# TensorE's eight semaphore increments moved from the matmul to a drain instruction behind it

## The chip, the core and the metric

The program runs on one core of one Trainium2 chip. The metric is device microseconds of one execution: 4861.47 us in the median of three runs (4859.7 to 4867.23). Five engines with queues of their own work on it: TensorE (PE, its weight loads PEld), VectorE (DVE), ScalarE (ACT), GpSimd (POOL) and SyncE (SP), which only issues DMAs. They order their work by semaphores: a counter that one engine raises and another waits for.

## What is computed

Two graph layers on 12,500 nodes of 128 features and 212,500 edges, sorted by their destination:

```python
h = relu(layernorm(x))
msg = relu(h[src] + edge_attr)                    # per edge
z = (1 + eps) * h + segment_sum(msg, dst)         # per node
x = x + relu(z @ W1 + b1) @ W2 + b2
h = relu(layernorm(x))
bf = exp(-128 * (dist[:, None] - mu) ** 2)        # per edge, 128 wide
bf = ssp(ssp(bf @ W1 + b1) @ W2 + b2)             # ssp(v) = softplus(v) - log 2
msg = h[src] * edge_attr * bf * cutoff(dist)
x = x + ssp(segment_prod(msg, dst) @ W3 + b3)
```

All matmuls are in fp32, except a one-hot count and a spread of distances in bf16.

## The kernel before

The edges are padded to 416 batches of 512 (four columns of 128). The program has five parts, one after the other: layernorm of the nodes, **stage 0** (`edges_0`, the sum over edges, and beside it the filter network of the second layer), the two node products, **stage 1** (`edges_1`, the product over edges) and the last product. `pipeline` runs a stage: every engine has its own program of the same steps `s`, and in step `s` it does one batch of each of several phases, each phase at a lag (`live(s, 3, NB)` is batch `s - 3`). The steps run in a loop of four steps a turn, and the counts that are waited for are computed in registers (`wait`, line 53). The order within a step is the order in which the lines stand.

**The gathers.** GpSimd fetches the rows `h[src]` with four indirect DMAs a batch (L335 in stage 0, L370 in stage 1) into one of four buffers; it waits for the list of indices and for the buffer of four batches ago to have been read.

**TensorE in a step of stage 0**, in order: one matmul that spreads the distances over 128 rows (L559, semaphore `spread`, read by ScalarE); the first filter product (L565, `z1_done`, ScalarE); the second (L571, `z2_done`, ScalarE); four transposes of the edge features (L534, `e_turned`, VectorE and SyncE); four transposes of the message and the window sum (L534 and L585, four matmuls on a one-hot; `win0`, VectorE). An fp32 matmul shows as two records, as in "x2" and "x8".

**TensorE in a step of stage 1**: eight transposes of the gathered and masked rows (L534, `h_turned`, VectorE); four transposes of the scan (L534, `scan_turned`, ScalarE); four fp32 matmuls that pick each node's product (L634) and four in bf16 that count (L639, `win1`, ScalarE). VectorE's step is a one-hot (L861), the window update (L871, a drain of VectorE's own at L872, L873), two products (L888, L889) and a scan (L893).

The helper `turn` issues four transposes and returns the last, so that a semaphore can be hung on it:

```python
def turn(out_bank, tile_of):
    for t in range(T):
        last = nc.tensor.transpose(out_bank[:, t * P:(t + 1) * P], tile_of(t), ident[:])
    return last
```

Of the kernel before, what the change touches and what calls it, by code (L numbers as in the profile page):

```python
# [30 lines left out]
P = 128  # L31
# [9 lines left out]
PARTS = 3  # L41
# [33 lines left out]
def program(nc, x_rows, x_cols, src_t, dst_t, prev_t, next_t, dst_rows, base, dist_t, dist_rows,  # L75
# [16 lines left out]
    with ExitStack() as ctx:  # L92
# [3 lines left out]
        def sem(name):  # L96
            return ctx.enter_context(nc.semaphore(name))

        def sems(name, n):
# [3 lines left out]
        bank = [ctx.enter_context(nc.psum_tensor(f"bank{i}", [P, B], F32)) for i in range(8)]  # L103
# [5 lines left out]
        ones_bf = sb("ones_bf", [P, P], BF16)  # L109
# [4 lines left out]
        w01, w02, w11, w12, w13 = (sb(n, [P, P]) for n in ("w01", "w02", "w11", "w12", "w13"))  # L114
# [16 lines left out]
        eb = [sb(f"edges{i}", [P, B]) for i in range(4)]  # L131
        mb = [sb(f"message{i}", [P, B]) for i in range(2)]
        hot = [sb(f"hot{i}", [P, B]) for i in range(2)]
        parts = [sb(f"dist_parts{i}", [PARTS, B], BF16) for i in range(4)]
        bf = [sb(f"basis{i}", [P, B]) for i in range(2)]
# [3 lines left out]
        a1 = [sb(f"hidden{i}", [P, B]) for i in range(2)]  # L139
        fo = [sb(f"filtered{i}", [P, B]) for i in range(2)]  # L140

        rest_rows, start_rows = mb, [sb(f"start_rows{i}", [P, B]) for i in range(2)]
        rest, start = bf + y1, a1 + y2
        by_node = y1 + y2
        scan, scan_rows = fo, [sb(f"scan_rows{i}", [P, B]) for i in range(2)]
# [50 lines left out]
        added, hot0, relu0, turned0, win0, acc0 = (sem(n) for n in (  # L196
            "added", "hot0", "relu0", "turned0", "win0", "acc0"))
        spread, squared, basis = sem("spread"), sem("squared"), sem("basis")
        z1_done, z2_done, exp_pair, cap_pair, log_pair, ssp1, ssp2 = (sem(n) for n in (
            "z1_done", "z2_done", "exp_pair", "cap_pair", "log_pair", "ssp1", "ssp2"))  # L200
        e_turned, filtered = sem("e_turned"), sem("filtered")
# [3 lines left out]
        masked, h_turned, start_done, rest_done, scanned = (sem(n) for n in (  # L205
            "masked", "h_turned", "start_done", "rest_done", "scanned"))
# [18 lines left out]
        def in_edge_order(tile):  # L225

            return tile[:].rearrange("f (p t) -> f t p", t=T)
# [301 lines left out]
        @block.tensor  # L529
        def _(pe):  # L530
# [6 lines that stand above are left out]
            def turn_a(s, u):  # L537
                k = u % 2
                wait(pe, a_norm, s + 1)
                wait(pe, a_acc, s - 3)  # L540
                turn(bank[u], lambda t: mb[k][:, t * P:(t + 1) * P]).then_inc(a_turned, 1)

            pe.wait_ge(first_in, FIRST)
            pipeline(pe, NG, 0, turn_a)


            pe.wait_ge(bad_ready, 1)
            bad = cut_start
            for c in range(T):
                last = nc.tensor.matmul(bank[4 + c][0:1, 0:CH], ones[:, 0:1], bad[:, c * CH:(c + 1) * CH],  # L550
                                        start=True, stop=True)
            last.then_inc(bad_sum, 1)

            def edges_0(s, u):
                if live(s, 0, NB):

                    wait(pe, dist_in[u], fills(s, u, 4, 16))
                    wait(pe, squared, s)
                    nc.tensor.matmul(bank[7][:], ones_bf[0:PARTS, :], parts[u][:], start=True, stop=True).then_inc(spread, 1)  # L559
                if live(s, 1, NB):  # L560

                    b, k = s - 1, (u - 1) % 2
                    wait(pe, basis, b + 1)
                    wait(pe, ssp1, b - 1)
                    nc.tensor.matmul(bank[k][:], w11[:], bf[k][:], start=True, stop=True).then_inc(z1_done, 1)  # L565
                if live(s, 3, NB):

                    b, k = s - 3, (u - 3) % 2
                    wait(pe, ssp1, b + 1)
                    wait(pe, ssp2, b - 1)  # L570
                    nc.tensor.matmul(bank[2 + k][:], w12[:], a1[k][:], start=True, stop=True).then_inc(z2_done, 1)  # L571
                if live(s, 4, NB):
                    b, r = s - 4, u % 4
                    wait(pe, e_in[r], fills(b, r, 4, 16))
                    wait(pe, filtered, b)
                    turn(bank[4], lambda t: eb[r][:, t * P:(t + 1) * P]).then_inc(e_turned, 1)
                if live(s, 2, NB):

                    b, k = s - 2, u % 2
                    wait(pe, relu0, b + 1)  # L580
                    wait(pe, acc0, b)
                    turn(bank[5], lambda t: mb[k][:, t * P:(t + 1) * P])
                    wait(pe, hot0, b + 1)
                    for t in range(T):
                        last = nc.tensor.matmul(bank[6][:, k * P:(k + 1) * P], mb[k][:, t * P:(t + 1) * P],  # L585
                                                hot[k][:, t * P:(t + 1) * P], start=(t == 0), stop=(t == T - 1))
                    last.then_inc(win0, 1)

            pe.wait_ge(bad_read, 1)
            pe.wait_ge(a_acc, NG)  # L590
            pipeline(pe, NB, 4, edges_0)

            def mlp_0(s, u):
                if live(s, 0, NG):
                    k = u % 2
                    wait(pe, b_relu, s - 1)
                    nc.tensor.matmul(bank[k][:], w01[:], acc[:, bass.ds(s * B + 1, B)], start=True, stop=True).then_inc(b_hid, 1)
                if live(s, 1, NG):
                    j, k = s - 1, (u - 1) % 2
                    wait(pe, b_relu, j + 1)  # L600
                    wait(pe, b_x1, j - 1)
                    nc.tensor.matmul(bank[2 + k][:], w02[:], bf[k][:], start=True, stop=True).then_inc(b_mlp, 1)
                if live(s, 2, NG):
                    j, r = s - 2, (u - 2) % 4
                    wait(pe, b_x1, j + 1)
                    wait(pe, b_norm, j - 3)
                    turn(bank[4 + r], lambda t: in_edge_order(by_node[r])[:, t, :]).then_inc(b_turned, 1)

            pe.wait_ge(acc0, NB)
            pe.wait_ge(ssp2, NB)  # L610
            pipeline(pe, NG, 2, mlp_0)

            def edges_1(s, u):
                if live(s, 1, NB):

                    b, k = s - 1, (u - 1) % 2
                    wait(pe, masked, b + 1)
                    wait(pe, rest_done, b - 1)
                    turn(bank[k], lambda t: start_rows[k][:, t * P:(t + 1) * P])
                    turn(bank[2 + k], lambda t: rest_rows[k][:, t * P:(t + 1) * P]).then_inc(h_turned, 1)  # L620
                if live(s, 2, NB):

                    b, k = s - 2, u % 2
                    wait(pe, scanned, b + 1)
                    wait(pe, scan_copied, b - 1)
                    turn(bank[4 + k], lambda t: in_edge_order(scan[k])[:, t, :]).then_inc(scan_turned, 1)
                if live(s, 3, NB):

                    b, k = s - 3, (u - 3) % 2
                    wait(pe, scan_copied, b + 1)  # L630
                    wait(pe, hot1, b + 1)
                    wait(pe, acc1, b - 1)
                    for t in range(T):
                        nc.tensor.matmul(bank[6 + k][:, 0:P], scan_rows[k][:, t * P:(t + 1) * P],  # L634
                                         hot[k][:, t * P:(t + 1) * P], start=(t == 0), stop=(t == T - 1))

                    halves = hot[k][:].bitcast(BF16).rearrange("p (t w two) -> p t w two", t=T, two=2)
                    for t in range(T):
                        last = nc.tensor.matmul(bank[6 + k][:, P:2 * P], ones_bf[:], halves[:, t, :, 1],  # L639
                                                start=(t == 0), stop=(t == T - 1))  # L640
                    last.then_inc(win1, 1)

            pe.wait_ge(b_norm, NG)
            pipeline(pe, NB, 3, edges_1)

            def last_product(s, u):
                wait(pe, c_ssp, s - 3)
                nc.tensor.matmul(bank[u][:], w13[:], acc[:, bass.ds(s * B + 1, B)], start=True, stop=True).then_inc(c_z, 1)

            pe.wait_ge(acc1, NB)  # L650
            pipeline(pe, NG, 0, last_product)
# [324 lines left out]
```

## Time and profile before

| | us |
|---|---|
| median of three runs | 4861.47 |
| span of the profiled execution | 6009.4 |
| of it stage 0 (89.0 to 2951.0) | 2862.0 |
| of it stage 1 (3053.6 to 5928.5) | 2874.9 |
| of it the three other parts | 272.5 |

The profiled execution is one by itself, and its span is 1147.9 us longer than the median of the runs without the profiler; what lies around its span is not known. Its rows are therefore good for durations, for the distance from one instruction to the next and for the order of things, and a sum made from them has to be set against its own span first. Times of the span are us from its start. TensorE's clock is told as a share of 2.4 GHz: 1.00, or 0.50 at its lower level.

### The profile page before, as it was taken

How to read it: one execution, taken by the hardware profiler on the slowest of the kernel's cores; microseconds unless marked ns; L12 is line 12 of the kernel's file. 1: busy time of each engine (PE TensorE's matmuls, PEld its weight loads, DVE VectorE, ACT ScalarE, POOL GpSimd, SP SyncE). 2: the span in 40 equal slices, each digit the busy share in tenths (PEclk: the TensorE clock that was granted, in tenths of full speed). 3: DMA queues.
4: the chain of work that ended last, by engine and by line, in shares of the span. 5: the costliest groups of instructions: out<-in, count | busy, mean ns of one | idle time of the engine just before them, and what ended most of it. 6: DMA issues, size and time to landing. Idle time of an engine off the chain costs nothing.

```text
span 6009.4 us, 90368 instructions
## 1 busy us (share of the span) xinstructions
PE 3761.9 (63%) x19078; PEld 2762.6 (46%) x19078; DVE 3730.4 (62%) x6193; ACT 3083.6 (51%) x7037; POOL 3513.6 (58%) x3403
## 2 busy tenths in 40 slices
PE   4677776776777777776745555555555555555555
PEld 2444444444444444444434454444555445545443
DVE  7555665666665665655676666666666566656566
ACT  5555555555555565555654444444444444444444
POOL 4555565655565665555356565555666556656564
PEclk9788888888888888888877777777777777777778
DMA  5333443333343343333532222222322223223224
GB/s 167 108 115 111 116 117 115 116 115 116 115 118 115 116 121 116 116 111 112 154 117 78 72 78 73 73 74 75 81 78 77 72 76 79 78 74 81 72 76 125
DMA packets 435744, 601.19 MB, mean 100 GB/s; under 512 B 197769, under 2 KB 199145, under 8 KB 435713
## 3 DMA queue, kind: packets, MB, share of 16 engines
q1 hardware_dynamic: 327504, 376.23, 20.9%
q0 software_dynamic: 108208, 224.66, 14.4%
q14 instruction: 26, 0.21, 0.0%
q8 instruction: 6, 0.10, 0.0%
HBM read 463.98 MB, written 136.54 MB: 100 GB/s over the span
## 4 chain that ended last, share of the span: by engine, by line
another core or an unknown queue 28%; issue 19%; DVE 19%; PE 15%; DVEq 11%; ACT 6%; DMA 1%; ACTq 0%; POOL 0%; SPq 0%; POOLq 0%
PE bank L534 5%; DVEq L740 5%; DVEq L872 4%; DVE basis L889 3%; DVE logs L889 3%; PE bank L565 3%; PE bank L585 2%; PE bank L571 2%; DVE hot L776 2%; DVE filtered L799 2%; PE bank L634 2%; DVE hidden L803 1%; DVE logs L767 1%; ACT logs L431 1%
## 5 line engine op out<-in xcount | busy, mean ns | idle before, releaser
L370 POOL DMA_INDIRECT gathered<-h,idx x1664 | 1754.7, 1055 | 1136.1 <-DMA idx<-in_src_t 607.2
L335 POOL DMA_INDIRECT gathered<-h,idx x1664 | 1685.8, 1013 | 1229.9 <-DMA idx<-in_src_t 629.0
L534 PE MATMUL bank<-ident,message 128*128 128x128 f32 x3428 | 645.3, 321 | 619.2 <-issue 272.2
L534 PE MATMUL bank<-ident,filtered 128*128 128x128 f32 x1664 | 371.1, 358 | 901.6 <-DVE filtered L893 519.9
L498 ACT ACTIVATE window<-bank 128x128 f32<-128x128 f32 x416 | 115.4, 277 | 1587.9 <-remote 1192.6
L634 PE MATMUL bank<-hot,scan_rows 128*128 128x128 f32 x3328 | 628.6, 350 | 367.6 <-issue 221.7
L534 PEld LDWEIGHTS bank<-ident,message 128*128 128x128 f32 x3428 | 492.1, 168 | 674.2 <-issue 598.1
L634 PEld LDWEIGHTS bank<-hot,scan_rows 128*128 128x128 f32 x3328 | 572.9, 259 | 400.4 <-issue 234.6
L534 PEld LDWEIGHTS bank<-ident,filtered 128*128 128x128 f32 x1664 | 261.9, 213 | 1004.7 <-issue 529.6
L565 PE MATMUL bank<-basis,w 128*128 128x512 f32 x832 | 555.3, 754 | 237.4 <-issue 137.2
L510 ACT ACTIVATE start_rows<-gathered,cut_start 128x128 f32<-128x128 f32 x1664 | 656.1, 394 | 19.5 <-DVE end_place L850 10.2
L512 ACT ACTIVATE message<-gathered,cut_rest 128x128 f32<-128x128 f32 x1664 | 653.9, 393 | 0.0
L431 ACT ACTIVATE logs<-logs 128x1024 f32<-128x1024 f32 (+1 forms) x418 | 440.4, 1054 | 415.6 <-DVE logs L767 312.8
L808 DVE TENSOR_TENSOR filtered<-filtered,bank 128x512 f32<-128x512 f32 x416 | 283.7, 682 | 541.0 <-remote 442.5
L442 ACT ACTIVATE basis<-bank,neg_mu 128x512 f32<-128x512 f32 x416 | 281.4, 676 | 581.4 <-remote 528.4
L861 DVE TENSOR_TENSOR hot<-iota,end_place 128x512 f32<-128x512 f32 x416 | 283.3, 681 | 407.3 <-remote 394.7
L888 DVE TENSOR_TENSOR hidden<-bank,edges 128x512 f32<-128x512 f32 x208 | 224.2, 1078 | 491.8 <-remote 346.2
L585 PE MATMUL bank<-hot,message 128*128 128x128 f32 x3328 | 528.1, 311 | 0.0
L585 PEld LDWEIGHTS bank<-hot,message 128*128 128x128 f32 x3328 | 492.9, 227 | 0.0
L571 PE MATMUL bank<-hidden,w 128*128 128x512 f32 x832 | 491.2, 676 | 0.0
L786 DVE TENSOR_TENSOR acc<-acc,bank 128x128 f32 x416 | 117.7, 283 | 551.8 <-remote 535.9
L534 PE MATMUL bank<-ident,start_rows 128*128 128x128 f32 x1664 | 346.0, 345 | 42.7 <-ACT message L512 33.6
(107 smaller groups left out, 6537.3 us busy)
## 6 DMA issues: line engine op xcount, KB each, us to landing
edges<-in_edge SPq DMA_DIRECT2D x416, 256.0 KB
filtered_edges<-filtered SPq DMA_DIRECT2D x416, 256.0 KB
edges<-filtered_edges SPq DMA_DIRECT2D x416, 256.0 KB
gathered<-h,idx POOLq DMA_INDIRECT x3328
idx<-in_src_t SPq DMA_DIRECT2D x832, 2.0 KB
h<-message SPq DMA_DIRECT2D x50, 256.0 KB, 2.1
dist_parts<-dist_parts SPq DMA_DIRECT2D x416, 3.0 KB
gathered<-in_x_rows SPq DMA_DIRECT2D x25, 256.0 KB, 2.8
```

The lines of the kernel that those rows point to most:

```text
L335: pool.indirect_dma_start(out=ga[u][:, t * P:(t + 1) * P], out_offset=None, in_=h0_dram, in_offset=bass.IndirectOffsetOnAxis(ap=idx[u][:, ...
L370: pool.indirect_dma_start(out=ga[u][:, t * P:(t + 1) * P], out_offset=None, in_=h1_dram, in_offset=bass.IndirectOffsetOnAxis(ap=idx[u][:, ...
L431: nc.scalar.activation(z, z, ACT.Ln, bias=0.5, scale=0.5).then_inc(log_pair, 1)
L510: nc.scalar.activation(start_rows[k][:, t * P:(t + 1) * P], ga[u][:, t * P:(t + 1) * P], ACT.Copy, scale=cut_start[:, bass.ds(s * T + t, 1)])
L512: last = nc.scalar.activation(rest_rows[k][:, t * P:(t + 1) * P], ga[u][:, t * P:(t + 1) * P], ACT.Copy, scale=cut_rest[:, bass.ds(s * T + ...
L534: last = nc.tensor.transpose(out_bank[:, t * P:(t + 1) * P], tile_of(t), ident[:])
L565: nc.tensor.matmul(bank[k][:], w11[:], bf[k][:], start=True, stop=True).then_inc(z1_done, 1)
L571: nc.tensor.matmul(bank[2 + k][:], w12[:], a1[k][:], start=True, stop=True).then_inc(z2_done, 1)
L585: last = nc.tensor.matmul(bank[6][:, k * P:(k + 1) * P], mb[k][:, t * P:(t + 1) * P], hot[k][:, t * P:(t + 1) * P], start=(t == 0), stop=( ...
L634: nc.tensor.matmul(bank[6 + k][:, 0:P], scan_rows[k][:, t * P:(t + 1) * P], hot[k][:, t * P:(t + 1) * P], start=(t == 0), stop=(t == T - 1))
L740: return dve.value_load(code[0:1, bass.ds(b, 1)], min_val=0, max_val=AW - P)
L889: V.tensor_tensor(in_edge_order(rest[r]), rows(bank[2 + k]), rows(eb[r]), ALU.mult).then_inc(rest_done, 1)
```

## The change

In both edge stages the eight `then_inc` calls of TensorE move from the matmul (or the last transpose) to a `pe.drain()` that follows it. Five of these stand in a step of stage 0 and three in a step of stage 1. Nothing else moves: the semaphores, their counts, who waits for them, and the matmuls are the same. Outside the two stages TensorE goes on raising its semaphores on the matmul.

```diff
--- before.py
+++ after.py
@@ -556,24 +556,28 @@
 
                     wait(pe, dist_in[u], fills(s, u, 4, 16))
                     wait(pe, squared, s)
-                    nc.tensor.matmul(bank[7][:], ones_bf[0:PARTS, :], parts[u][:], start=True, stop=True).then_inc(spread, 1)
+                    nc.tensor.matmul(bank[7][:], ones_bf[0:PARTS, :], parts[u][:], start=True, stop=True)
+                    pe.drain().then_inc(spread, 1)
                 if live(s, 1, NB):
 
                     b, k = s - 1, (u - 1) % 2
                     wait(pe, basis, b + 1)
                     wait(pe, ssp1, b - 1)
-                    nc.tensor.matmul(bank[k][:], w11[:], bf[k][:], start=True, stop=True).then_inc(z1_done, 1)
+                    nc.tensor.matmul(bank[k][:], w11[:], bf[k][:], start=True, stop=True)
+                    pe.drain().then_inc(z1_done, 1)
                 if live(s, 3, NB):
 
                     b, k = s - 3, (u - 3) % 2
                     wait(pe, ssp1, b + 1)
                     wait(pe, ssp2, b - 1)
-                    nc.tensor.matmul(bank[2 + k][:], w12[:], a1[k][:], start=True, stop=True).then_inc(z2_done, 1)
+                    nc.tensor.matmul(bank[2 + k][:], w12[:], a1[k][:], start=True, stop=True)
+                    pe.drain().then_inc(z2_done, 1)
                 if live(s, 4, NB):
                     b, r = s - 4, u % 4
                     wait(pe, e_in[r], fills(b, r, 4, 16))
                     wait(pe, filtered, b)
-                    turn(bank[4], lambda t: eb[r][:, t * P:(t + 1) * P]).then_inc(e_turned, 1)
+                    turn(bank[4], lambda t: eb[r][:, t * P:(t + 1) * P])
+                    pe.drain().then_inc(e_turned, 1)
                 if live(s, 2, NB):
 
                     b, k = s - 2, u % 2
@@ -582,9 +586,9 @@
                     turn(bank[5], lambda t: mb[k][:, t * P:(t + 1) * P])
                     wait(pe, hot0, b + 1)
                     for t in range(T):
-                        last = nc.tensor.matmul(bank[6][:, k * P:(k + 1) * P], mb[k][:, t * P:(t + 1) * P],
+                        nc.tensor.matmul(bank[6][:, k * P:(k + 1) * P], mb[k][:, t * P:(t + 1) * P],
                                                 hot[k][:, t * P:(t + 1) * P], start=(t == 0), stop=(t == T - 1))
-                    last.then_inc(win0, 1)
+                    pe.drain().then_inc(win0, 1)
 
             pe.wait_ge(bad_read, 1)
             pe.wait_ge(a_acc, NG)
@@ -617,13 +621,15 @@
                     wait(pe, masked, b + 1)
                     wait(pe, rest_done, b - 1)
                     turn(bank[k], lambda t: start_rows[k][:, t * P:(t + 1) * P])
-                    turn(bank[2 + k], lambda t: rest_rows[k][:, t * P:(t + 1) * P]).then_inc(h_turned, 1)
+                    turn(bank[2 + k], lambda t: rest_rows[k][:, t * P:(t + 1) * P])
+                    pe.drain().then_inc(h_turned, 1)
                 if live(s, 2, NB):
 
                     b, k = s - 2, u % 2
                     wait(pe, scanned, b + 1)
                     wait(pe, scan_copied, b - 1)
-                    turn(bank[4 + k], lambda t: in_edge_order(scan[k])[:, t, :]).then_inc(scan_turned, 1)
+                    turn(bank[4 + k], lambda t: in_edge_order(scan[k])[:, t, :])
+                    pe.drain().then_inc(scan_turned, 1)
                 if live(s, 3, NB):
 
                     b, k = s - 3, (u - 3) % 2
@@ -636,9 +642,9 @@
 
                     halves = hot[k][:].bitcast(BF16).rearrange("p (t w two) -> p t w two", t=T, two=2)
                     for t in range(T):
-                        last = nc.tensor.matmul(bank[6 + k][:, P:2 * P], ones_bf[:], halves[:, t, :, 1],
+                        nc.tensor.matmul(bank[6 + k][:, P:2 * P], ones_bf[:], halves[:, t, :, 1],
                                                 start=(t == 0), stop=(t == T - 1))
-                    last.then_inc(win1, 1)
+                    pe.drain().then_inc(win1, 1)
 
             pe.wait_ge(b_norm, NG)
             pipeline(pe, NB, 3, edges_1)
```

## Rows read from the trace of the kernel before

**Rows 1.** The page: span, and shares of the chain that ended last

```profile
span 6009.4 us, 90368 instructions
...
another core or an unknown queue 28%; issue 19%; DVE 19%; PE 15%; DVEq 11%; ACT 6%; DMA 1%; ACTq 0%; POOL 0%; SPq 0%; POOLq 0%
```

**Rows 2.** Windows by stage: length, busy us (count), clock, DMA share, GB/s

```profile
89.00:2951.00 2862.00, 2036.04 (x8679) 1275.78 (x8680) 1709.64 (x2899) 1636.24 (x2483) 1685.77 (x1664) 0.84 0.39 114
...
3053.60:5928.50 2874.90, 1580.92 (x9885) 1411.32 (x9886) 1808.82 (x2478) 1279.15 (x4134) 1754.70 (x1664) 0.73 0.29 76
```

**Rows 3.** The page's costliest groups: the two gathers on POOL

```profile
L370 POOL DMA_INDIRECT gathered<-h,idx x1664 | 1754.7, 1055 | 1136.1 <-DMA idx<-in_src_t 607.2
L335 POOL DMA_INDIRECT gathered<-h,idx x1664 | 1685.8, 1013 | 1229.9 <-DMA idx<-in_src_t 629.0
```

**Rows 4.** Timeline of POOL in stage 0: start us, us, instruction, [idle before]

```profile
1620.65 1.05 POOL L335 DMA_INDIRECT gathered<-h,idx  x1 [0.30 <-issue]
```

**Rows 5.** Timeline of PE's matmuls, one step of stage 0

```profile
1615.39 0.38 PE L559 MATMUL bank<-dist_parts,ones_bf 3*128 3x512 bf16 x1
1615.70 1.12 PE L565 MATMUL bank<-basis,w 128*128 128x512 f32 x2
1616.66 1.02 PE L571 MATMUL bank<-hidden,w 128*128 128x512 f32 x2
1617.52 0.60 PE L534 MATMUL bank<-ident,edges 128*128 128x128 f32 x4
1617.96 0.60 PE L534 MATMUL bank<-ident,message 128*128 128x128 f32 x4
1618.39 1.06 PE L585 MATMUL bank<-hot,message 128*128 128x128 f32 x8
1619.38 0.38 PE L559 MATMUL bank<-dist_parts,ones_bf 3*128 3x512 bf16 x1
```

**Rows 6.** Line 92, the program's end: PE's own drain (ns min/median/max, start us)

```profile
L92 PEldq DRAIN  x1: 2302/2302/2302, 5988.6 to 5988.6; - x1
```

**Rows 7.** Timeline at the program's end: PE's last matmuls

```profile
5987.27 3.60 PE L648 MATMUL bank<-acc,w 128*128 x4 [1.12 <-DVE logs L909]
```

**Rows 8.** Timeline of DVE, one step of stage 1, a drain between L871 and L873

```profile
4301.68 0.67 DVE L861 TENSOR_TENSOR hot<-iota,end_place 128x512 f32<-128x512 f32 x1
4302.26 0.28 DVE L871 TENSOR_TENSOR window<-window,bank 128x128 f32<-128x128 f32 x1
4302.69 0.29 DVE L873 TENSOR_TENSOR acc<-acc,window 128x128 f32 x1 [0.15 <-issue]
4303.15 1.10 DVE L888 TENSOR_TENSOR hidden<-bank,edges 128x512 f32<-128x512 f32 x1 [0.17 <-DVE acc L873]
4304.09 1.07 DVE L889 TENSOR_TENSOR basis<-bank,edges 128x512 f32<-128x512 f32 x1
4305.19 1.22 DVE L893 TENSOR_TENSOR_SCAN filtered<-basis,hidden 128x512 f32<-128x512 f32 x1
```

**Rows 9.** Line 53, the waits: register work of PE's sequencer (ns)

```profile
L53 PEldq ALU_OP  x1476: 32/32/42, 44.4 to 5982.8; - x185
```

**Rows 10.** Timeline in stage 0: ScalarE releases PE

```profile
1513.67 0.64 ACT L460 ACTIVATE basis<-basis 128x512 f32<-128x512 f32 x1
...
1514.36 0.30 PEld L565 LDWEIGHTS bank<-basis,w 128*128 128x128 f32 x2 [0.35 <-ACT basis L460]
```

**Rows 11.** Timeline of PE in stage 1, one step

```profile
4915.39 0.63 PE L639 MATMUL bank<-hot,ones_bf 128*128 128x128 bf16 x4
4915.84 1.12 PE L534 MATMUL bank<-ident,start_rows 128*128 128x128 f32 x4
...
4918.47 1.13 PE L534 MATMUL bank<-ident,filtered 128*128 128x128 f32 x4 [0.66 <-DVE filtered L893]
4919.40 1.91 PE L634 MATMUL bank<-hot,scan_rows 128*128 128x128 f32 x8
4921.10 0.63 PE L639 MATMUL bank<-hot,ones_bf 128*128 128x128 bf16 x4
```

**Rows 12.** Windows: that step of stage 1

```profile
4915.00:4921.00 6.00, 5.34 (x27) 4.80 (x27) 5.51 (x8) 3.88 (x13) 0.00 (x0) 0.50 0.13 44
```

## The prediction

> **What bounds the kernel now.** I began with the span and the chain, because the profiled execution is no plain copy of the timed ones. Its span is 6009.4 us, and 28% of its chain lies with a queue that the profile can't name [rows 1]: stretches in which no engine is held up by the program. The median is 4861.47 us, 1147.9 us (19%) less than the span. So I can't move a stage's length over to the median. What can be carried over is an engine's own work for a step.
>
> The stages come next. Each row gives the length, then the busy time of PE, its weight loads, VectorE, ScalarE and POOL, and the granted clock. Two stages of 416 steps make 5736.9 us of the span and all else 272.5 us; no engine is busy for more than 71% of a stage [rows 2]. A busy share doesn't find the bound here, so I price each engine's step.
>
> POOL: a gather takes 1.013 us on average in stage 0 and 1.055 us in stage 1 [rows 3], and 0.30 us pass before the next without any wait [rows 4]. Four of them are 5.25 and 5.42 us a step, 2185 and 2255 us a stage. Set against its own span this nearly closes: with the 629.0 and 607.2 us in which POOL waited for its indices [rows 3] it gives 2814 of 2862.0 us and 2862 of 2874.9 us. In the median, 4861.5 - 272.5 = 4589 us are left for both stages (what lies around the span is in it too), and POOL's bare 4440 us are 97% of that. So I read the timed runs as paced by POOL, with 149 us, 0.18 us a step, left over: 5.43 us a step in stage 0, 5.60 us in stage 1.
>
> TensorE: in stage 0, where nothing holds it, a step goes from one spread matmul at 1615.39 to the next at 1619.38, 3.99 us, gapless [rows 5]. It has 5.43 - 3.99 = 1.44 us a step to spare. VectorE in stage 1 has 0.67 + 0.28 + 0.29 + 1.10 + 1.07 + 1.22 = 4.63 us of work [rows 8], also below POOL's.
>
> **The change, part by part.** No work is removed or moved. Five drains are added to a step of stage 0, three to one of stage 1: 2080 and 1248 in all. A drain makes TensorE's queue stand until the matmul ahead of it has ended; behind it are held the next group's register work, its waits, its weight load and its matmuls. That removes an overlap that the rows show. It has three terms.
>
> *Tail.* A group begins before the one ahead of it has ended (times less 1600): second product before the first's end by 15.70 + 1.12 - 16.66 = 0.16 us, edge transposes by 16.66 + 1.02 - 17.52 = 0.16, message transposes by 17.52 + 0.60 - 17.96 = 0.16, the first product by 15.39 + 0.38 - 15.70 = 0.07, the next spread by 18.39 + 1.06 - 19.38 = 0.07 [rows 5]. Sum 0.62 us.
>
> *Weights.* The first product's weights weren't loaded ahead: from its start to the next group are 0.96 us, where the second product, loaded ahead, takes 0.86 [rows 5]. Three groups that now load ahead lose that: 3 x 0.10 = 0.30 us. The other two load late already.
>
> *Restart*, from the end of the matmul to the next weight load. The trace of before has no drain between matmuls. From below: 0.05 us, if a drain costs no more than a wake by ScalarE, whose activation ends at 1514.31 and the load starts at 1514.36 [rows 10]. PE's one drain at the end of the program ends at 5990.9, some 0.04 us behind the last matmul (5987.27 + 3.60 = 5990.87) [rows 6, 7]. The nearest row is VectorE's own drain: 0.15 us from the end of L871 to the start of L873 [rows 8]. Behind PE's drain there is register work for the counts, 0.03 us each [rows 9], which used to run ahead. I take 0.15 + 0.03 = 0.18 us, with 0.05 and 0.25 (three such) as the ends. Five make 0.90 us (0.25 to 1.25).
>
> Sum for stage 0: 0.62 + 0.30 + 0.90 = 1.82 us (1.17 to 2.17), a PE step of 5.81 us (5.16 to 6.16) against POOL's 5.43. So TensorE becomes the bound of stage 0 and the stage grows by 0.38 x 416 = 158 us (0 to 304). The first 1.44 us of the drains cost nothing, covered by POOL's pace; without that cover they would be 599 us more.
>
> A rule of the Trainium skill speaks for a smaller price: "VectorE: DVE Perf Modes", section "The DRAIN you can't avoid", puts the DRAINs of a program's frame at about 12 ns, constant, on all engines. By it, eight drains would be 0.1 us for the two steps and wholly hidden. The trace's frame drain on PE lasted 2302 ns, because matmuls were still running [rows 6]; here it disagrees. "PSUM — Partial Sum Buffer", section "Engine vs sequencer instructions", speaks against the change: the increment belongs on the producing matmul, since a drain waits until the engine is fully idle. That last end, 0.04 us behind the matmul, agrees.
>
> Stage 1, clock at 1.00: PE's work is well below POOL's pace, and the rows of such steps leave it idle, so the drains are hidden. But the clock averaged 0.73 there [rows 2]: 2 x (1 - 0.73) = 54% of the time at the lower level. A step at 0.50 [rows 12] runs from 4915.39 to 4921.10, 5.71 us, already beside the pace, with 0.66 us of idle before the scan's transposes [rows 11]. The drain ahead of that idle is hidden in it. The other two remove tails of 18.47 + 1.13 - 19.40 = 0.20 and 15.39 + 0.63 - 15.84 = 0.18 us (times less 4900) [rows 11], and add two restarts of 0.18 and one late weight load of 0.10: 0.84 us. On 54% of 416 steps that is 189 us. Part comes back: gathers land ahead, up to the four buffers, and at full clock VectorE's 4.63 us can catch up 0.6 to 0.7 us of a 5.60 us pace on each of the other 191 steps, 124 us. I take 65 us, with 0 and 0.84 x 416 = 349 us as the ends.
>
> Every semaphore also rises some 0.04 us later. Nobody stands on that: for instance the basis activation needs 0.64 us [rows 10] while PE has 1.86 us of transposes and window sums (17.52 to 19.38) before the next step [rows 5]. If that cover went, eight of them over 416 steps would be 133 us.
>
> Sum: 4861 + 158 + 65 = 5084; I say 5085 us.
>
> **The rivals.** *Hidden* (not slower). One place decides it, the restart in stage 0: below (1.44 - 0.92) / 5 = 0.10 us PE's step stays under 5.43 us and POOL goes on setting the pace. PE's end drain with 0.04 plus a wake of 0.05 comes to 0.09, which speaks for it; VectorE's 0.15, and the register work, against. Time: 4861 us. Chance 0.14. The 12 ns of the Trainium skill's page lead to the same place.
>
> *The clock stays low.* The drains thin out PE's work, and in stage 1 it already falls to the lower level after idle. If it stays there the whole stage pays 349 us: 4861 + 158 + 349 = 5368 us. For it: 0.73 before any drain; against: PE is denser when it is the late engine. Chance 0.14.
>
> *POOL isn't the pace.* If the 4589 us come from waits between engines and POOL's gathers are shorter without the profiler, no drain is covered: 1.82 x 416 + 349 = 1106 us, 5967 us. Against it: POOL's account closes within 48 us in both stages. Chance 0.06.
>
> **How the numbers follow.** The forecast, TensorE over POOL in stage 0 and a small loss in stage 1, has 0.66 and runs by itself from 4900 to 5300 us. The low end of the range, 4870, leaves out most of the hidden case; the high end, 5450, takes in the clock case and leaves out the last. About 0.2% of this time (10 us) is what a measurement can tell from no change. Slower: 0.66 + 0.14 + 0.06 = 0.86; same 0.11 and faster 0.03 share the hidden case.
>
> **What would show it.** In the profile after, each of the eight groups ends, a drain ends some 0.04 us behind it, and no weight load of the next group starts before that. Gapless full-clock steps of stage 0 should be 5.2 to 6.2 us apart at the spread matmul, and 0.18 us should lie between a group's end and the next load. POOL's waits for indices should grow in stage 0. In stage 1 the drain before the scan's transposes should only shorten an idle, and the clock should be near 0.73. The prediction is wrong if the restart is under 0.10 us, if POOL's gathers get longer or shorter, or if the clock of either stage moves.

## The result, and the profile after

The changed kernel takes 5120.95 us in the median against 4864.35 us on the same chip: ratio 1.0522, 95% interval 1.0507 to 1.0538. That is 256.6 us more; forecast were 224 us (5085 us, range 4870 to 5450). One of the four runs of the changed kernel took 5285 us at a granted clock of 0.82 and is left out of the ratio.

The span of the profile that stands ahead of the prediction, 6009.4 us, lies far above the timed runs; the kernel before was therefore profiled again, and that execution's span is 4850.5 us. The profile after is 5118.9 us long, so that these two can be subtracted stage by stage. The stages of the changed kernel (stage 0, the part between, stage 1; length, then busy us of PE, its weight loads, VectorE, ScalarE and POOL, then clock, DMA share, GB/s), which answer to [rows 2]:

```profile
89.30:2602.60 2513.30, 1963.55 (x8658) 1018.13 (x8659) 1679.49 (x2895) 1670.74 (x2480) 1679.94 (x1664) 1.00 0.45 130
2602.60:2712.40 109.80, 80.17 (x287) 39.79 (x285) 89.33 (x384) 77.77 (x197) 10.92 (x2) 0.92 0.64 203
2712.40:5042.30 2329.90, 1629.59 (x9916) 1326.21 (x9916) 1837.56 (x2489) 1296.89 (x4146) 1822.97 (x1664) 0.81 0.36 94
```

The same two stages of the kernel before, profiled again:

```profile
89.90:2371.40 2281.50, 1796.58 (x8721) 1108.23 (x8722) 1674.26 (x2911) 1633.86 (x2493) 1774.61 (x1664) 0.99 0.51 144
...
2472.50:4775.00 2302.50, 1425.29 (x9917) 1340.77 (x9918) 1829.30 (x2487) 1282.41 (x4146) 1795.66 (x1664) 0.83 0.37 95
```

Of the 268.4 us between the two spans stage 0 has 231.8 us (5.48 to 6.04 us a step), stage 1 27.4 us (5.53 to 5.60) and everything else 9 us. The gathers, which answer to [rows 3], say who waits (busy us, mean ns | idle before, and what ended it); first the changed kernel:

```profile
L370 POOL DMA_INDIRECT gathered<-h,idx x1664 | 1823.0, 1096 | 522.7 <-issue 474.9 <-DMA idx<-in_src_t 47.8
L335 POOL DMA_INDIRECT gathered<-h,idx x1664 | 1680.0, 1010 | 887.2 <-issue 525.6 <-DMA idx<-in_src_t 361.6
```

and the kernel before, profiled again:

```profile
L370 POOL DMA_INDIRECT gathered<-h,idx x1664 | 1795.7, 1079 | 522.6 <-issue 468.4 <-DMA idx<-in_src_t 54.2
L335 POOL DMA_INDIRECT gathered<-h,idx x1664 | 1774.6, 1066 | 561.2 <-issue 503.6 <-DMA idx<-in_src_t 57.6
```

In the kernel before POOL's idle time is the 0.30 us between two gathers and little else, in both stages: nothing holds it up. In the changed kernel that is still so in stage 1 (522.7 us of idle, as before), but in stage 0 POOL waits for 361.6 us for indices, which come late. SyncE fetches them, in one queue with the edge features, and that queue now stands for the drain behind the edge transposes (us in total, times, longest); in the kernel before, profiled again, it waited 84.0 us for those transposes:

```profile
SPq L53 <- PEq L580: 1500.5, 412, 14.3
```

POOL has stopped being the pace of stage 0.

TensorE has taken over. Its matmuls in stage 0 of the changed kernel, one gapless step and the end of the next, answer to [rows 5]:

```profile
1317.31 0.38 PE L559 MATMUL bank<-dist_parts,ones_bf 3*128 3x512 bf16 x1 [0.22 <-issue]
1317.92 1.10 PE L566 MATMUL bank<-basis,w 128*128 128x512 f32 x2 [0.23 <-issue]
1319.25 1.10 PE L573 MATMUL bank<-hidden,w 128*128 128x512 f32 x2 [0.23 <-DVE filtered L805]
1320.57 0.63 PE L534 MATMUL bank<-ident,edges 128*128 128x128 f32 x4 [0.23 <-issue]
1321.43 0.63 PE L534 MATMUL bank<-ident,message 128*128 128x128 f32 x4 [0.23 <-issue]
1321.90 1.06 PE L589 MATMUL bank<-hot,message 128*128 128x128 f32 x8
1323.17 0.38 PE L559 MATMUL bank<-dist_parts,ones_bf 3*128 3x512 bf16 x1 [0.22 <-issue]
...
1325.11 1.10 PE L573 MATMUL bank<-hidden,w 128*128 128x512 f32 x2 [0.23 <-issue]
...
1327.75 1.06 PE L589 MATMUL bank<-hot,message 128*128 128x128 f32 x8
1329.54 0.37 PE L559 MATMUL bank<-dist_parts,ones_bf 3*128 3x512 bf16 x1 [0.73 <-issue]
```

Every group behind a drain now begins 0.22 or 0.23 us after the one ahead of it has ended, where in [rows 5] it began 0.07 or 0.16 us before that. At four of the five nothing in the program is waited for ("issue"). The gap of the second product at 1319.25 is put down to VectorE's L805, but it is no longer than the one at 1325.11, which waits for nothing: it is the drain and what follows it on TensorE's own queue. The step is 1323.17 - 1317.31 = 5.86 us. The last gap is 0.73 us: there the loop turns. The weight loads of the same stretch show the restart:

```profile
1319.22 0.30 PEld L573 LDWEIGHTS bank<-hidden,w 128*128 128x128 f32 x2 [1.03 <-issue]
1320.54 0.42 PEld L534 LDWEIGHTS bank<-ident,edges 128*128 128x128 f32 x4 [1.03 <-issue]
```

The first product ends at 1317.92 + 1.10 = 1319.02 and the next weight load begins at 1319.22: 0.20 us. Of these the drain itself ends 0.02 us behind the matmul (its records' ends against the matmuls'), and the other 0.18 us are spent up to the load. On the other side of that, VectorE waits for a drain in every step, as in this row:

```profile
1321.33 0.69 DVE L814 TENSOR_TENSOR filtered<-filtered,bank 128x512 f32<-128x512 f32 x1 [1.60 <-PEq L580]
```

### The profile page after: what moved, and what is told of

The parts are those of the page before. It is cut to its first block, busy times and chain, and to the rows that moved or that the text cites. A ratio compares the mean times of both kernels' runs of the same rounds, so it can differ in the third digit from the quotient of the medians.

```text
span 5118.9 us, 93696 instructions
## 1 busy us (share of the span) xinstructions
PE 3740.7 (73%) x19078; PEld 2419.4 (47%) x19078; DVE 3724.2 (73%) x6193; ACT 3134.8 (61%) x7037; POOL 3576.2 (70%) x3403
## 4 chain that ended last, share of the span: by engine, by line
issue 33%; POOL 21%; PEld 17%; PEldq 11%; DMA 7%; DVE 6%; ACT 3%; DVEq 2%; SPq 1%; ACTq 0%; POOLq 0%; PE 0%
POOL gathered L370 20%; PEld bank L534 6%; PEld bank L589 6%; DMA gathered<-h,idx 3%; DMA idx<-in_src_t 3%; PEldq L574 2%; PEldq L560 2%; PEldq L53 2%; PEld bank L573 2%; PEldq L580 1%; PEld bank L566 1%; DVE filtered L805 1%; ACT message L512 1%; PEldq L567 1%; DVE basis L895 1%
## 5 line engine op out<-in xcount | busy, mean ns | idle before, releaser
L335 POOL DMA_INDIRECT gathered<-h,idx x1664 | 1680.0, 1010 | 887.2 <-issue 525.6
L370 POOL DMA_INDIRECT gathered<-h,idx x1664 | 1823.0, 1096 | 522.7 <-issue 474.9
L534 PE MATMUL bank<-ident,message 128*128 128x128 f32 x3428 | 601.9, 304 | 163.8 <-issue 104.3
L640 PEld LDWEIGHTS bank<-hot,scan_rows 128*128 128x128 f32 x3328 | 506.7, 233 | 212.0 <-issue 209.0
L534 PEld LDWEIGHTS bank<-ident,message 128*128 128x128 f32 x3428 | 442.2, 157 | 262.0 <-issue 228.3
L566 PE MATMUL bank<-basis,w 128*128 128x512 f32 x832 | 460.5, 635 | 98.9 <-issue 98.3
L534 PEld LDWEIGHTS bank<-ident,start_rows 128*128 128x128 f32 x1664 | 215.2, 166 | 582.8 <-ACT message L512 341.7
L456 ACT ACTIVATE logs<-bank,c 128x512 f32<-128x512 f32 x416 | 286.2, 688 | 275.1 <-PEq L574 275.0
L589 PE MATMUL bank<-hot,message 128*128 128x128 f32 x3328 | 440.4, 275 | 0.0
L589 PEld LDWEIGHTS bank<-hot,message 128*128 128x128 f32 x3328 | 405.2, 192 | 0.0
L534 PEld LDWEIGHTS bank<-ident,edges 128*128 128x128 f32 x1664 | 174.7, 141 | 438.4 <-issue 438.4
L448 ACT ACTIVATE logs<-bank,c 128x512 f32<-128x512 f32 x416 | 285.8, 687 | 124.2 <-PEq L567 94.6
```

What stands on the lines that cost most here:

```text
L335: pool.indirect_dma_start(out=ga[u][:, t * P:(t + 1) * P], out_offset=None, in_=h0_dram, in_offset=bass.IndirectOffsetOnAxis(ap=idx[u][:, ...
L370: pool.indirect_dma_start(out=ga[u][:, t * P:(t + 1) * P], out_offset=None, in_=h1_dram, in_offset=bass.IndirectOffsetOnAxis(ap=idx[u][:, ...
L456: nc.scalar.activation(y2[k][:], bank[2 + k][:], ACT.Exp, bias=c12[:]).then_inc(exp_pair, 1)
```

## The experiments

Ratios are to the kernel before on the same chip, with a 95% interval.

**The kernel before, for a plain profile.** No edit; it ran twice, on two chips.

> The kernel before, unchanged, for a profile whose span is near the timed runs. Pace theory (POOL's gathers set both stages, TensorE idles): stage 0 about 2260 us, 5.43 us a step, stage 1 about 2330 us, 5.60 us a step as in the changed kernel; POOL's waits for indices under 60 us a stage; TensorE's spread matmul in stage 0 paced by POOL, not at its own 3.99 us. Rival (waits between engines set the pace, POOL's gathers are shorter in a plain run): POOL waits for 300 us or more in a stage.

> The kernel before, unchanged, for a profile on the same chip as the two runs beside it: gathers 1.06 to 1.07 us in stage 0, of which about 600 of 1664 start while VectorE runs with two inputs from SBUF or in the clamp of the logarithms, stage 0 2270 to 2300 us.

Stage 0 2281.5 and 2277.1 us, stage 1 2302.5 and 2306.2 us, gathers of stage 0 at 1.066 and 1.064 us, and not one idle time of POOL over 0.5 us inside either stage. POOL sets both stages. The spread matmuls of stage 0 lie 5.43 us apart in the mean, but unevenly: most of them 4.8 to 6.4 us.

**Drains in stage 0 alone.** The three drains of `edges_1` are taken back.

```diff
-                    turn(bank[2 + k], lambda t: rest_rows[k][:, t * P:(t + 1) * P])
-                    pe.drain().then_inc(h_turned, 1)
+                    turn(bank[2 + k], lambda t: rest_rows[k][:, t * P:(t + 1) * P]).then_inc(h_turned, 1)
```

(and likewise `scan_turned` and `win1`)

> Drains in stage 0 alone, five a step; stage 1 raises its semaphores on the matmul. Pace theory: the whole loss is here, ratio 1.050 to 1.054 (5110 to 5130 us), stage 0 2513 us, stage 1 2330 us. Rival (about 65 us of the loss stand in stage 1, as the prediction's sum had it): ratio 1.038 to 1.041. Rival (the lower clock in stage 1 costs the larger part): under 1.025.

5096.8 us, ratio 1.050 (1.048 to 1.052); stage 0 2514.5 us. Nearly the whole loss is here.

**Drains in stage 1 alone.** The five of `edges_0` are taken back instead.

> Drains in stage 1 alone, three a step. Pace theory: hidden behind POOL's 5.60 us a step, ratio 0.998 to 1.002 (4855 to 4875 us), POOL without a wait in stage 1. Rival (prediction's sum): 1.013, 4929 us. Rival (clock stays low): 1.07.

4870.0 us, ratio 1.0038 (1.0025 to 1.0051), 18 us more. Small, but not nothing: the expectation missed. POOL has no wait in stage 1 here either; its gathers themselves have become longer, 1.097 us instead of 1.079:

```profile
L370 POOL DMA_INDIRECT gathered<-h,idx x1664 | 1825.2, 1097 | 522.9 <-issue 474.2 <-DMA idx<-in_src_t 48.7
```

1664 x 0.018 = 30 us, which is what stage 1 grew by (2332.3 against 2302.5 us); stage 0, without a drain, was 9 us shorter in this profile. So the three drains cost no TensorE time that POOL waits for, and still lengthen the stage through POOL. The profiles themselves scatter nearly as much: the seven without drains in stage 1 have gathers of 1.075 to 1.088 us there (2295.5 to 2317.1 us), the three with drains 1.091 to 1.097 (2323.0 to 2332.3). The two groups don't overlap, but the 18 us of the timed runs (12 to 25) are the better size.

**The drain without the semaphore.** All eight drains stay, each semaphore goes back on the matmul ahead.

```diff
-                    nc.tensor.matmul(bank[k][:], w11[:], bf[k][:], start=True, stop=True)
-                    pe.drain().then_inc(z1_done, 1)
+                    nc.tensor.matmul(bank[k][:], w11[:], bf[k][:], start=True, stop=True).then_inc(z1_done, 1)
+                    pe.drain()
```

(and likewise the other seven)

> All eight drains stay, but each semaphore is raised on the matmul ahead of its drain again, so no reader is told later than before the change. Queue theory (the loss is that TensorE's queue stands behind a drain and then restarts): same time as the changed kernel, 5105 to 5135 us, spread matmuls 5.86 to 6.37 us apart. Rival (the loss is that the readers are told later): back to 4865 us.

5087.6 us, ratio 1.0488 (1.0468 to 1.0508), below the range that was expected. The spread matmuls:

```profile
1302.69 0.38 PE L559 MATMUL bank<-dist_parts,ones_bf 3*128 3x512 bf16 x1 [0.20 <-issue]
1308.48 0.38 PE L559 MATMUL bank<-dist_parts,ones_bf 3*128 3x512 bf16 x1 [0.20 <-issue]
```

5.79 us apart: raising the semaphore from the drain makes each restart 0.014 us longer (0.07 us over five), 0.07 x 416 = 29 us of the loss. The rest of what stage 0 lost comes from the drain standing in the queue, whoever raises the semaphore. That the readers are told late is refuted as the cause.

**Four drains in stage 0.** Stage 1 as before, and `win0` back on the last matmul of the window sum, so that no drain stands ahead of the loop's turn.

```diff
-                    pe.drain().then_inc(win0, 1)
+                    last.then_inc(win0, 1)
```

> Stage 0 with four drains: the window sum (the last group of a step) raises win0 on its matmul again, so the loop's turn can run ahead under it; stage 1 as before. Queue theory: the spread matmul 5.57 us apart instead of 5.86 (the win0 gap was 0.29 us longer), the loop's turn gives no longer step of 6.37 us, mean near 5.64 us, stage 0 2320 to 2370 us, ratio 1.009 to 1.019. Rival (each drain costs a like share of the loss, one fifth): ratio 1.040.

4922.4 us, ratio 1.0112 (1.0076 to 1.0148); stage 0 2347.2 us, 5.64 us a step. In a row of spread matmuls the long step at the loop's turn is gone:

```profile
1299.80 0.38 PE L559 MATMUL bank<-dist_parts,ones_bf 3*128 3x512 bf16 x1
...
1305.39 0.38 PE L559 MATMUL bank<-dist_parts,ones_bf 3*128 3x512 bf16 x1
...
1310.97 0.39 PE L559 MATMUL bank<-dist_parts,ones_bf 3*128 3x512 bf16 x1
...
1316.55 0.38 PE L559 MATMUL bank<-dist_parts,ones_bf 3*128 3x512 bf16 x1
...
1322.34 0.38 PE L559 MATMUL bank<-dist_parts,ones_bf 3*128 3x512 bf16 x1
```

5.59, 5.58 and 5.58 us, the third with the turn in it; the step behind the turn takes 5.79 us, which makes the mean of 5.64. Without this one drain of five stage 0 is 2514.5 - 2347.2 = 167 us shorter, of the 233 us that it lost: the loss doesn't go by the number of drains. That is 0.40 us a step, 0.13 of it for the turn (6.37 - 5.86 us in one step of four). This drain is no dearer than the mean of the five (0.38 us, from the runs with three gathers below); it weighs so much because POOL's pace covers most of the other four.

**Three drains, and two.** With three, `spread` is back on its matmul too, and drains stand behind the two products and the edge transposes. With two, they stand behind the spread and the window sum only.

> Stage 0 with three drains, those behind the two filter products and the edge transposes; spread and win0 on their matmuls. Queue theory: TensorE's own step is about 5.3 us, under POOL's 5.48, so POOL paces again and the loss is gone: ratio 0.998 to 1.005, POOL without a wait. Rival (loss in proportion to the drains, three fifths): ratio 1.030.

> Stage 0 with two drains, behind the spread and behind the window sum; stage 1 as before. Queue theory: TensorE's own step is 4.6 us, 5.1 us at the loop's turn, under POOL's 5.48, so nothing is lost: ratio 0.995 to 1.004, POOL without a wait. Beat theory (three drains gained because TensorE's step, just under POOL's, set VectorE to an even beat in which fewer gathers start beside a VectorE instruction that lengthens them): no gain here, the beat is too short, gathers 1.05 to 1.07 us. Rival (any drain in stage 0 spreads the work and gains): 0.990 or less.

Two drains: 4851.6 us, ratio 0.9986 (0.9969 to 1.0003), as expected: gapless TensorE steps of 4.55 us, POOL sets the pace and nothing is lost. Three drains: 4805.8 us, ratio 0.9884 (0.9855 to 0.9913). That is faster than the kernel before, which neither expectation had. It was run again on another chip, beside a profile of the kernel before:

> The kernel with three drains in stage 0 once more, beside a profile of the kernel before from the same chip. Beat theory: faster than before again, ratio 0.985 to 0.993, gathers of stage 0 at 1.035 to 1.040 us, stage 0 2230 to 2250 us. Rival (its first result came from that chip alone): ratio 0.997 to 1.004.

4821.1 us, ratio 0.9931 (0.991 to 0.9952). The gain is smaller there, at the edge of what was expected, but it stands; this is the fastest complete version here. TensorE's steps are 5.31 to 5.55 us and even, POOL doesn't wait, and its gathers are shorter. The mean of TensorE's steps, 5.38 us, without a wait for another engine, is now also POOL's: both set the pace. Three drains, then before on the same chip:

```profile
L335 POOL DMA_INDIRECT gathered<-h,idx x1664 | 1733.9, 1042 | 561.0 <-issue 535.7 <-DMA idx<-in_src_t 25.3
```

```profile
L335 POOL DMA_INDIRECT gathered<-h,idx x1664 | 1770.2, 1064 | 561.0 <-issue 502.1 <-DMA idx<-in_src_t 58.8
```

1770.2 - 1733.9 = 36 us, and stage 0 is 2277.1 - 2240.6 = 36.5 us shorter. In these two profiles the gain is entirely in how long a gather takes.

**Three gathers instead of four.** To take POOL's cover away, both kernels leave out the fourth gather of a batch (the last 128 edges aren't fetched, and their columns hold older rows).

```diff
-                for t in range(T):
+                for t in range(T - 1):
                     pool.indirect_dma_start(
...
-                    wait(dve, g0_in[u], fills(s, u, 4, 64))
+                    wait(dve, g0_in[u], fills(s, u, 4, 48))
```

(and likewise the three other waits for gathers, and stage 1)

> The kernel before with three gathers a batch instead of four: the last 128 edges of each batch aren't fetched, and their columns hold older rows. Pace theory (POOL sets both stages of before): POOL's step falls to 4.1 us, stage 0 to 1750 to 1870 us (TensorE and VectorE near 4.0 to 4.1 us), stage 1 to 1950 to 2120 us (VectorE's 4.65 us), the whole 3970 to 4260 us. Rival (waits between engines set the pace): over 4700 us.

> The changed kernel with three gathers a batch (the same part left out). Pace theory: stage 0 stays at 2513 us, since TensorE sets it; stage 1 loses POOL's cover and shows what three drains cost there, 4.7 to 5.2 us a step, 1950 to 2160 us; the whole 4740 to 4940 us, so the same eight drains cost some 700 us without POOL's cover against 260 with it. Rival: the same 260 us as with four gathers.

3963.0 us without drains, a little under the expected range, and 4762.7 us with them: the drains now cost 800 us instead of 257. The stages of the first, then of the second:

```profile
90.00:1813.90 1723.90, 1683.16 (x8679) 1095.01 (x8680) 1667.01 (x2899) 1582.73 (x2483) 1336.00 (x1248) 1.00 0.58 174
1916.20:3878.40 1962.20, 1403.60 (x9882) 1275.16 (x9883) 1807.68 (x2477) 1278.75 (x4134) 1406.98 (x1248) 0.84 0.37 98
```

```profile
89.70:2602.20 2512.50, 1962.79 (x8657) 1017.85 (x8657) 1679.52 (x2894) 1669.54 (x2479) 1284.20 (x1248) 1.00 0.40 119
2712.90:4675.90 1963.00, 1313.97 (x9882) 1080.14 (x9883) 1808.24 (x2477) 1279.34 (x4134) 1417.17 (x1248) 0.99 0.37 98
```

With a quarter less for POOL to do, stage 0 without drains falls from 2281.5 to 1723.9 us, which shows that POOL was the pace (the DMA engines were not: their share rises from 0.51 to 0.58); with drains it stays at 2512.5 us, which shows that POOL no longer is. The full price of five drains a step is (2512.5 - 1723.9) / 416 = 1.90 us; in the real kernel POOL's pace hid all but 0.56 us of it. In stage 1 the three drains cost 0.8 us in all: VectorE sets the step at 4.72 us, and TensorE's idle time takes them. As the clock is 0.99 with drains and 0.84 without, this pair doesn't show what they cost at the lower level.

## Why the prediction came out as it did

- **POOL sets the pace of before.** Right, as the plain profiles and the runs with three gathers showed: 5.48 and 5.53 us a step, for 5.43 and 5.60. The 0.18 us a step that the sum had left over were longer gathers: 1.066 and 1.079 us in the second profile, for 1.013 and 1.055.
- **Tail, weights, restart.** The gapless step was put at 5.81 us and came out at 5.86. The tails are gone as said, the restart is 0.20 us for 0.18, the drain ends 0.02 us behind its matmul for 0.04. For the weights 5.86 - 3.99 - 0.62 - 5 x 0.20 = 0.25 us are left, for 0.30.
- **TensorE becomes the bound of stage 0.** Right. The size was off: 158 us forecast, 232 measured, half as much again (the range of this term reached to 304). The term that was mis-sized is the restart, as the sum put it: five times one value, with 0.03 us of register work each. One step in four is gapless at 5.86 us; the others run 5.91, 6.07 and 6.37 us, mean 6.05. The distance from the end of a drain to the next weight load is 0.18 us with one register instruction between them, 0.27 and 0.28 us with two, and 0.68 us at the loop's turn, where a branch of 0.21 us and three others have to be gone through. [Rows 5] show no such gap, and with three gathers and no drain the step in which the loop turns takes 4.07 us against 4.00: this ran ahead under the matmuls before. The mean lies 0.19 us over the gapless step: 79 us a stage, which is the miss of 74 (the gapless step and POOL's pace both came out 0.05 us above the forecast, and cancel). The branch in the profile after (line 68, ns min/median/max):

```profile
L68 PEldq COMPARE_BRANCH  x216: 76/208/220, 53.1 to 5096.3; - x108
```

- **Stage 1 loses 65 us, on steps at the lower clock.** The step of the prediction that failed. The loss there is 18 us by the run with drains in stage 1 alone, and no step is longer because POOL waits: its idle time is as before, 522.9 us for 522.6, at a clock of 0.81. The share of slow steps was off as well: 54% came from the first profile, and at the 0.83 of the second it is 34%. The same sum then has 0.84 x 141 = 119 us lost and 0.65 x 275 = 179 us to be caught up, so no loss. What stands in its place is longer gathers (1.079 to 1.097 us), which the prediction didn't have; it had named a change in the gathers only as a thing that would prove it wrong. (In stage 0, where POOL is no longer the pace, they became shorter: 1.066 to 1.010 us.)
- **The total.** That 5085 us came so near to 5121 is in part luck: stage 0 was put 74 us too low, and stage 1 was put 38 us too high by the profile, 47 by the run with its drains alone.
- **The semaphore rises later, and nobody stands on it.** Right that no reader is the cause; but raising it from the drain costs TensorE's own queue 0.07 us a step, which was left out.
- **The rivals.** *Hidden* would have been right with two drains. *The clock stays low* is refuted: 0.81 in stage 1 after, 0.83 before. *POOL isn't the pace* is refuted. The uncovered price that it used, 1.82 us a step in stage 0, is near the 1.90 us measured (2.05 from a gapless step of 4.00 us to the mean of 6.05).
- **The Trainium skill's two rules.** By the constant 12 ns of the Trainium skill's page "VectorE: DVE Perf Modes", section "The DRAIN you can't avoid", the time would have stayed at 4861 us; the drains inside the program cost 0.38 us each on average where nothing covers them (1.90 us over five). The Trainium skill's page "PSUM — Partial Sum Buffer", section "Engine vs sequencer instructions", puts the increment on the matmul so that it tells of completion; the prediction took this for a rule on speed, but it is one on right results. The page also has a drain wait until the engine is fully idle; the drains' ends, 0.02 us behind the matmul's, agree. The price, 0.56 us a step for five drains and a gain for three, comes from the runs alone.

## What to carry to other kernels

Price a drain on TensorE by what it stops from running ahead (the tail of the last matmul, the next weight load, the register work, and the loop's branch if the drain is the last of the body), not by its own duration, and set the sum against the slack to the engine that paces the stage: here 1.9 us of drains cost nothing up to 1.3 us and everything beyond. A drain that need not be last in the body is better placed elsewhere: the turn cost 0.51 us every four steps. And when no engine waits, look at whether the pacing engine's instructions keep their length: both small effects here, 18 us lost in stage 1 and 36 us won with three drains, sit there.

## What the runs showed of the hardware

A gather's time goes with what VectorE does when it starts. Two engines in stage 1 of the kernel before:

```profile
3507.03 1.22 DVE L893 TENSOR_TENSOR_SCAN filtered<-basis,hidden 128x512 f32<-128x512 f32 x1
3508.08 0.95 POOL L370 DMA_INDIRECT gathered<-h,idx  x1 [0.31 <-issue]
3508.17 0.67 DVE L861 TENSOR_TENSOR hot<-iota,end_place 128x512 f32<-128x512 f32 x1
...
3511.69 1.23 DVE L893 TENSOR_TENSOR_SCAN filtered<-basis,hidden 128x512 f32<-128x512 f32 x1
3511.87 1.81 POOL L370 DMA_INDIRECT gathered<-h,idx  x1 [0.30 <-issue]
```

The one that starts as the scan ends takes 0.95 us, though a one-hot runs beside most of it; the one that starts with the scan takes 1.81. Counted over stage 1 (by the VectorE instruction that runs 0.05 us after a gather's start): 431 of 1664 gathers start in the scan or the one-hot, which read two operands from SBUF, and take 1.43 us on average; the other 1233 take 0.96. With drains in stage 1 it is 544 instead of 431 (1.38 us): in the scan 385 instead of 388, in the one-hot 159 instead of 43. A wait leads from the drains to these starts. The one-hot, which waited for nothing before, now waits for the drain behind the window sum (changed kernel; us in total, times, longest):

```profile
DVE hot L867 <- PEq L647: 102.5, 128, 1.0
```

In stage 0 of the kernel before 601 gathers start in the addition, the one-hot or the clamp L767; with three drains it is 515. That is 14 of the 36 us; the other 23 are the product L808, in which 223 start before (1.05 us) and none with three drains. That these starts are the cause of the longer gathers is read from the traces; no run took one of those VectorE instructions away. The Trainium skill, "SBUF — State Buffer", section "Who interferes with whom", says that a VectorE instruction with two SBUF inputs contends with a GpSimd instruction that reads SBUF; the gathers that start in the scan, the one-hot or the addition agree. The one-hot beside the first gather above doesn't lengthen it, and gathers that start in the clamp, which reads one operand, take 1.15 us too, so the second input alone doesn't account for these times; what else does stays open. Why an even TensorE step of 5.3 us makes the costly starts fewer, and one of 4.6 us doesn't, stays open too.

With the drains TensorE's granted clock was higher where it might have been lower: 0.99 instead of 0.84 in stage 1 with three gathers (full speed nearly throughout, instead of about a third of the time at the lower level), where the step was the same 4.72 us. With four gathers it was 0.81 instead of 0.83. What made the difference isn't shown.
